# Product stages: VectorE aggregates and takes statistics right behind the gated product, normalisation follows, GpSimd's roots two groups ahead

### What is the reference?

```python
zn = layer_norm(z, ln_in_w, ln_in_b)
a = sigmoid(zn @ w_ag + b_ag) * (zn @ w_ap + b_ap)
b = sigmoid(zn @ w_bg + b_bg) * (zn @ w_bp + b_bp)     # projection stage
p = einsum('bijc,bkjc->bikc', a, b)                    # product stage, first time (outgoing)
p = einsum('bjic,bjkc->bikc', a, b)                    # product stage, second time (incoming)
p = layer_norm(p, ln_out_w, ln_out_b) @ w_z + b_z
g = sigmoid(zn @ w_g + b_g)
z = z + p * g
```

### What does the change do?

VectorE's slot becomes: aggregation of group n+2 (its statistics were taken a slot earlier), statistics of n+3, normalisation of p of n+1, its part of `xn` of n+1, gated product of n. Its waits for its own statistics and its own `pn` stand ahead of the gated product. GpSimd's root in slot n belongs to group n+2 where it belonged to n+3. The start of a stage takes two aggregations and two roots ahead where it took three.

```diff
-                for e in range(3):
+                for e in range(2):
                     power(e % 2, e + 1)
 
                 def slot(quarter, it, j):
                     s = Slot(quarter, it, j)
-                    if s.has(3):
-                        power(1 - j % 2, s.group(4))
                     b = j % 2
+                    if s.has(2):
+                        power(b, s.group(3))
 
                     pool.wait_ge(y_stored[b], (it * (SLOTS // 2) + ((quarter - 1) * (EG // 2) + j // 2)) * 16 + STORED_AHEAD)
                     pool.wait_ge(gated_set, s.group(1) + GATED_AHEAD)
...
                 for e in range(3):
                     statistics(e % 2, (0, e * GK))
                     dve.wait_ge(stats_set, e + 1)
-                    if e == 2:
-                        normalise(0, (0, 0), 1)
-                        dve.wait_ge(pn_set, 1)
-                    aggregate(e % 2)
+                    if e < 2:
+                        aggregate(e)
+                normalise(0, (0, 0), 1)
+                dve.wait_ge(pn_set, 1)
                 dve.wait_ge(x_loaded[0], 16)
                 normalise_x(0, 0, (0, 0), act_share(0))
 
                 def slot(quarter, it, j):
                     s = Slot(quarter, it, j)
                     b = j % 2
-                    if s.has(1):
-                        dve.wait_ge(pT_done, s.group(1))
-                        normalise(1 - b, s.place(1), s.group(2))
+                    if s.has(2):
+                        aggregate(b)
                     if s.has(3):
                         if s.last and j + 3 == SLOTS:
                             dve.wait_ge(p_copied, (quarter + 1) * NB * BH + P_AHEAD)
                         statistics(1 - b, s.place(3))
-                        dve.wait_ge(stats_set, s.group(4))
                     if s.has(1):
+                        dve.wait_ge(pT_done, s.group(1))
+                        normalise(1 - b, s.place(1), s.group(2))
                         buf = (j + 1) % SLOTS
                         dve.wait_ge(x_loaded[buf], s.x_uses(1) * 16)
                         dve.wait_ge(xT_done, s.group(1))
                         normalise_x(1 - b, buf, s.place(1), act_share(quarter))
                     if s.has(3):
-                        aggregate(1 - b)
+                        dve.wait_ge(stats_set, s.group(4))
+                        dve.wait_ge(pn_set, s.group(2))
                     dve.wait_ge(z_done, s.group(1) + Z_AHEAD)
```

### What does the profiler show before the change?

One profiled execution on the slowest core, in us unless ns is written; L12 is line 12 of the kernel. 1 busy time (PEld: TensorE's weight loads), 2 busy tenths in 40 slices (PEclk: granted clock), 3 DMA queues, 4 the chain that ended last, 5 costly groups with the idle time before them and its releaser, 6 DMA issues. The chain is left out here.

```text
span 4581.5 us, 121246 instructions
## 1 busy us (share of the span) xinstructions
PE 4118.9 (90%) x35360; PEld 3364.4 (73%) x35360; DVE 3190.7 (70%) x10981; ACT 3183.2 (69%) x6214; POOL 1877.6 (41%) x3120
## 2 busy tenths in 40 slices
PE   6999999999999999997999869999769995899997
PEld 5777777777777777774778658999657785799986
DVE  4666666666666666664999708889979994389888
ACT  4666666666666666664999726777769994477776
POOL 4333333333333333332444304545544441155555
PEclk9999999999999999998999989999989997999999
DMA  4555555555555555554588698999337777999973
GB/s 113 145 144 144 144 144 144 144 144 144 143 144 143 144 144 144 143 144 126 148 230 233 200 348 308 319 319 329 125 111 221 221 239 233 351 334 315 318 244 115
DMA packets 728658, 910.16 MB, mean 199 GB/s; under 512 B 49056, under 2 KB 413088, under 8 KB 724384
## 3 DMA queue, kind: packets, MB, share of 16 engines
q1 hardware_dynamic: 728480, 908.26, 66.3%
HBM read 471.87 MB, written 234.88 MB: 154 GB/s over the span
## 5 line engine op out<-in xcount | busy, mean ns | idle before, releaser
L251 DVE TENSOR_REDUCE at_row_max<-at_bank_s 128x2 f32<-128x512 f32 x1024 | 702.2, 686 | 292.6 <-PE at_bank_s L368 292.4
L317 ACT ACTIVATE at_pT<-at_bank_sT 128x512 f32<-128x512 f32 x1024 | 581.9, 597 | 41.7 <-PE at_bank_sT L380 35.3
L380 PE MATMUL at_bank_sT<-at_packed 128*128 128x256 f32 x2048 | 521.0, 336 | 0.7 <-ACT at_pT L317 0.5
L225 POOL TENSOR_TENSOR at_var_eps<-at_mean_var,at_eps 128x2 f32<-128x2 f32 x256 | 49.9, 195 | 1084.2 <-DVE at_mean_var L298 1084.2
L324 ACT ACTIVATE at_parts<-at_bank_kq 128x1024 fp32r<-128x1024 f32 x256 | 262.2, 1024 | 302.0 <-PE at_bank_kq L404 302.0
L368 PE MATMUL at_bank_s<-at_packed 96*128 96x256 f32 x2048 | 424.4, 306 | 10.7 <-issue 2.8
L292 DVE RECIPROCAL at_recip<-at_bank_o 128x8 f32<-128x8 f32 x256 | 53.1, 208 | 519.7 <-PE at_bank_o L453 519.7
L219 POOL TENSOR_SCALAR at_xn<-at_x_in,at_mean_var,at_rstd 128x128 f32<-128x128 f32 x512 | 402.3, 794 | 0.5
L380 PEld LDWEIGHTS at_bank_sT<-at_packed 128*128 128x128 f32 x2048 | 328.4, 190 | 43.8 <-issue 2.0
L337 ACT ACTIVATE at_heads<-at_bank_o 128x512 f32<-128x512 f32 x256 | 152.8, 597 | 280.2 <-PE at_bank_o L388 280.2
L368 PEld LDWEIGHTS at_bank_s<-at_packed 96*128 96x128 f32 x2048 | 313.3, 190 | 42.2 <-issue 22.5
(11 more groups left out here) (206 smaller groups left out, 11552.9 us busy)
## 6 DMA issues: line engine op xcount, KB each, us to landing
at_packed<-at_parts SPq DMA_DIRECT2D x1024, 192.0 KB, 3.3
ab<-po_ab_out SPq DMA_DIRECT2D x16, 4096.0 KB, 23.3
to_a_in<-ab SPq DMA_DIRECT2D x128, 512.0 KB, 4.9
to_b_in<-ab SPq DMA_DIRECT2D x128, 512.0 KB, 6.6
ab<-pi_ab_out SPq DMA_DIRECT2D x16, 4096.0 KB, 23.9
ti_a_in<-ab SPq DMA_DIRECT2D x128, 512.0 KB, 4.8
ti_b_in<-ab SPq DMA_DIRECT2D x128, 512.0 KB, 6.5
at_x_in<-in_x SPq DMA_DIRECT2D x256, 128.0 KB, 2.9
```

Source lines behind the costliest of these rows:

```text
L251: nc.vector.tensor_reduce(row_max[s.buf(0)][:, :, h], bank_s[h % 2][:].rearrange("p (t k) -> p t k", t=QT), AX_X, ALU.max).then_inc(row_ma ...
L317: nc.scalar.activation(pT[s.buf(-1)][pair][:, t, :, :].rearrange("p h q -> p (h q)"), bank_sT[t][:], ACT.Exp, scale=SCALE).then_inc(p_set, 1)
L380: last = nc.tensor.matmul(bank_sT[t][:, i * T:(i + 1) * T], packed[b][:, h, KEYS, t * P:(t + 1) * P], packed[b][:, h, QUERIES, :], start=T ...
```

### How fast was the old version?

| what | us |
|---|---|
| median of three runs | 4579.92 |
| profiled execution: its own time | 4583.35 |
| profiled execution: span of its instructions | 4581.5 |
| stretch 4000 to 4100 us, slots with a product: busy PE, DVE, ACT, POOL | 98.50, 91.20, 73.52, 51.54 |
| the same stretch: granted TensorE clock, DMA busy share, GB/s | 1.00, 0.95, 330 |
| stretch 4500 to 4580 us, last quarter: busy PE, DVE, ACT, POOL | 57.46, 69.72, 54.77, 43.17 |
| one slot of the last quarter, ScalarE: sigmoid, two bank copies, three `xn` | 0.60, 0.69 and 0.69, 1.25 |

### What was predicted before the run?

VectorE was taken to pace the last quarters and a nearly full TensorE the slots with a product; gains of 42 and 46 us less 6 us, stated as about 85 us, gave 4495 us, range 4460 to 4535 us.

### What happened to the run time?

Faster: a run takes 1.8% less time than it did.

The kernel after took 4496.76 us, the median of four runs (4495.61 to 4501.24), against 4580.63 us for the kernel before (four runs, 4579.19 to 4584.7). The ratio is 0.9817, with a 95% interval of 0.98 to 0.9834: 84 us, or 1.8%, faster.

What follows compares the result with a forecast made beforehand.

Steps and rivals of the forecast that it cites:

- The sum holds up the normalisation by about 1 us, a root does not.: VectorE, last quarter: four normalisations take 2.21 us beside GpSimd's sum y of 1.27 us, 1.12 us beside a root.
- Behind aggregation and statistics the normalisation overlaps 0.2 to 0.3 us of the sum and takes 1.35 us.: VectorE's slot: about 1.2 us of aggregation and statistics move beside y, so normalisation overlaps only y's last part.
- the way to a slower kernel, near 4605 us: Statistics held by y too, or normalisation still 2.2 us: transposes wait 0.1 to 0.2 us in 192 slots; slower's chance 0.04.
- The last quarter's slot falls from 4.32 to 3.7 us, worth 42 us.: Last quarter of two product stages: VectorE alone allows about 3.4 us, 3.7 us counted; 0.65 us on 32 slots each.
- VectorE's wait for its own statistics, 0.26 us a slot, goes.: VectorE's slots in the product stages: its wait for its own statistics, about 0.26 us a slot, disappears.
- TensorE's waits of 20 us in 400 nearly vanish, worth 46 us: 192 slots with a product: weight loads of transposes stop waiting for VectorE's xn, 20 us in 400 over 930 us.
- less 6 us at the quarters' ends: Quarter ends: statistics waiting for the next quarter's copies now stand ahead of normalisation, minus 6 us in all.
- DMA, at 0.95 busy, may hold some back.: Slots with a product: DMA, 0.95 busy, may hold back some of the 46 us gain; no size given.
- The sum is a gain of about 85 us.: Whole kernel: 42 us from last quarters, 46 us from slots with a product, minus 6 us at quarter ends.
- The rival cause: Rival B of the experiments: gain comes from the order itself, VectorE no longer waiting for its own statistics; no chance given.

### Why the time fell, and where the prediction held and where not

The main cause is that VectorE's normalisation of p and GpSimd's sum `y` no longer run at the same time. Beside the sum of 1.27 us the four normalisations of a group took 2.0 to 2.2 us; out of its way, all but its last 0.46 us, they take 1.31 us. With the sum cut to a quarter in the kernel before, and nothing reordered, the time was 4483.6 us, 96 us less than before. With the new order kept and the sum made to start with the normalisation again, it was 4558.8 us: 62 of the 84 us were gone.

How the contention looks is plain in one instruction. This is VectorE in the kernel before, in the last quarter, while the sum ran from 4502.15 to 4503.42 us, and below it the normalisations of that product stage from 3976 us on, with count and duration ns min/median/max:

```profile
4502.06 1.45 DVE L1011 TENSOR_SCALAR ti_pn<-ti_p_acc,ti_mean_var,ti_rstd 128x128 f32 x1
...
L1011 DVE TENSOR_SCALAR ti_pn<-ti_p_acc,ti_mean_var,ti_rstd x503: 332/341/1467, 3975.7 to 4572.1; 128x128 f32 x148, 128x128 f32<-128x128 f32 x20
```

One of the four normalisations, 0.34 us long as a rule, began just before the sum and ended just after it: it stood still for as long as the sum ran. This holds throughout: in the traces of all seven kernels, every instruction of the normalisation that took over 0.42 us has a sum beside it and ends 0.08 to 0.09 us behind that sum, the sums cut to 0.46 us included.

The Trainium skill, on the page "SBUF — State Buffer", section "SBUF: two separate sides", describes a pair of ports that VectorE, in the modes that use both of its ports, and GpSimd take by turns for a whole instruction, whichever starts first, the other one blocking. For the sum this trace agrees in that one instruction stands for the other's whole length, as the 1.45 us around a sum of 1.27 us show. It doesn't show who comes first: in about half of the cases in the kernel before, VectorE's instruction is recorded up to 0.10 us ahead of the sum and is the one held. For the root the trace doesn't agree: GpSimd's power lasted 1.02 us, and the four normalisations that ran beside 0.9 us of it took 1.10 us, where they take 1.09 us alone.

Point by point:

- *The sum holds up the normalisation by about 1 us, a root does not.* Right. 2.05 to 2.21 us beside the sum in three kernels, about 1.3 to 1.4 us beside 0.46 us of it, 1.10 us beside a root alone.
- *Behind aggregation and statistics the normalisation overlaps 0.2 to 0.3 us of the sum and takes 1.35 us.* Right in the time, 1.31 us; the overlap is 0.46 us. The statistics themselves are not slowed by the sum, so the way to a slower kernel, near 4605 us, did not open.
- *The last quarter's slot falls from 4.32 to 3.7 us, worth 42 us.* Right in mechanism, and the total of 41.2 us in both stages is close by an offset. The slot before was 4.41 us on average, as every second pair of slots took 4.49 us, and it fell to 3.63 us: 0.78 us where 0.65 us was forecast (and 4.32 less 3.7 is 0.62). That holds for the first 24 slots; the last seven intervals gained only 0.28 us each, as the last four of them, at 2.59 to 4.16 us, had been short in the kernel before already. VectorE waits 0.2 to 0.7 us a slot for ScalarE's sigmoid, so it no longer sets the pace alone; with the sum cut to a quarter as well, the slot lost only 0.1 us more.
- *VectorE's wait for its own statistics, 0.26 us a slot, goes.* It went, and it was larger in the last quarter: 0.37 us a slot.
- *In the 192 slots with a product TensorE's waits of 20 us in 400 nearly vanish, worth 46 us, less 6 us at the quarters' ends, where the normalisation now stands behind a wait for the next quarter's copies.* Right in mechanism and nearly in size: the 162 ordinary slots gained 34.9 us and the six ends 7.6 us, 42.5 us where 40 us was forecast. In the ordinary slots the waits vanished; TensorE was busy for 100 of 100 us at a granted clock of 1.00. Of the 20 us, 6 lay at the two quarter ends in that stretch (up to 1.0 us in a slot without a product); the rest is 0.2 us a slot, and so is the fall from 4.80 to 4.59 us. The loss at the ends is there too: TensorE waits 1.28 us before the transposes of p in the slot with that wait. With the next quarter's statistics moved to the end of this slot, in a single execution, the stretch of five intervals was 1.4 us shorter at each of the six, 8 us in all where 6 was forecast. It is outweighed by the two slots without a product, in which VectorE set the pace before: they fell from 4.41 to 3.88 and 3.39 us.
- *DMA, at 0.95 busy, may hold some back.* It did not: at 345 GB/s and 0.98 busy there was no wait for it in the ordinary slots.
- *The sum is a gain of about 85 us.* The terms as written, 42 and 46 less 6, add up to 82 us; that the total came within 1 us of the measured 84 us is in part luck, by this slip and by the offset in the last quarter.

The rival cause, VectorE's waits for its own statistics, is real, but its worth depends on what stands beside it. With the normalisation put back ahead of the statistics, so that it again took 2.06 us beside the sum, but with the waits gone, the kernel took 4535.9 us, 43 us less than before; a slot of the last quarter became 0.51 us shorter, of which 0.37 us is the wait and 0.14 us a slightly shorter normalisation. How the part in the ordinary slots, 11 us, divides stays open. Taking the sum out of the way brought the other 39 us. Taken the other way round, the order is worth nothing: with the sum cut to a quarter, the old order took 4483.6 us and the new one 4484.6 us. Once the normalisation is not held up, TensorE sets the pace of the ordinary slots in both (4.59 us), the old order's last quarter has 3.59 us a slot against 3.53 us, and the new order pays this back at the quarters' ends. So ending the hold is enough for the whole gain, and ending the waits for about half of it at most.

The 62 us lost by the sum beside the normalisation don't leave 22 us as the worth of the new order. In the ordinary slots and the last quarters 35 us of the gain stayed; but at the six ends the held normalisation stands behind the wait for the copies, and they took 13 us more than in the kernel before.

### What carries over to other kernels?

Look at single instructions of VectorE, not at the mean of a group: one of four that lasts as long as a GpSimd instruction beside it, and ends right behind it, is being held. It can be freed by putting work that is not held (here the statistics) into that time. Where an engine is only just the slowest, two reliefs don't add, so price each against the next limit. When a wait is summed over a stage, split it into the ordinary slots and the ends, and compare forecast and outcome over the same slots.

### What did the runs show of the hardware?

- GpSimd's sum of two 128x512 f32 tiles held one VectorE tensor-scalar instruction of 128x128 f32 for its whole length (0.34 us became 1.45 us), and the held instruction ended 0.08 to 0.09 us behind the sum every time, also where the sum was cut to 0.46 us. It left statistics (0.84 us for four) as they were. The sum itself took 1.27 us beside the normalisation and 1.28 us beside the statistics.
- GpSimd's power on 128x4 elements lasted 1.02 us, and the four VectorE instructions of 128x128 f32 beside 0.9 us of it took 1.10 us, as long as without anything beside them (1.09 us): it held VectorE by nothing that can be seen.
- TensorE ran 100 us with no idle time at a granted clock of 1.00, the 2.4 GHz level, while DMA moved 345 GB/s.
